# Graph convolutions and a mixture of experts: the preamble that sorts edges into windows, rebuilt, and the rows' weight product in steps

## The diff under test

- Source and destination are packed in int32 (destination times 3200 plus source), and stored from SBUF eight times, each time shifted by one chunk, to make the tensor of windows. Before, f32 words were stored once and then copied from DRAM to DRAM into overlapping windows.
- The chunk tops come from the destinations alone. ScalarE compares 16 of the 26 chunks with `Sign`, VectorE 10; the count is mended by a constant and a factor of one half.
- The five sets of codes are decoded one by one (the first ahead of strip 0, the others between quads 1, 3, 5 and 8), in f16, and both halves of a set are copied with one instruction.
- The rows' weight product is cut into steps: step i turns tile i, multiplies tile i-1 and splits tile i-2. Two steps stand ahead of strip 0 and 25 are spread over the 14 quads of strips 0 and 1. Strip 0's count product follows strip 1's quads.
- The first weights are loaded first, the other small inputs on GpSimd's queue; statistics, weight scaling and window starts are put in another order on VectorE. The squares of the expert weights come two strips later.

```diff
-            e.dma_start(win_dram, bass.AP(tensor=word_dram.tensor, offset=0, ap=[[CHUNK, NCHUNK], [1, WINDOW]])).then_inc(s_windows, 16)
+            e.wait_ge(s_packed, 1)
+            for k in range(SHIFTS):
+                e.dma_start(bass.AP(tensor=win_dram.tensor, offset=k * (WROWS * WINDOW - CHUNK), ap=[[EROW, EPARTS], [1, EROW]]), packed[:, :]).then_inc(s_windows, 16)
...
+            for c in BY_ACT:
+                if c >= CMP_RING:
+                    e.wait_ge(s_below_used, c - CMP_RING + 1)
+                e.activation(below[0:EPARTS, c % CMP_RING, 0:NG], first_dst[0:EPARTS, :], ACT.Sign, bias=below_cmax[0:EPARTS, c:c + 1]).then_inc(s_below_act, 1)
...
+        def scalar_row_step(e, i):
+            for a in ([0, 1] if i == 0 else [i + 1]):
+                if a < NT:
+                    if a == 0:
+                        e.wait_ge(s_norm, 1)
+                    if a >= 4:
+                        e.wait_ge(s_xturned, a - 3)
+                    e.activation(hbuf[:, a % 4, :], xt[:, a, :], ACT.Identity, bias=nmr_s[:, a:a + 1], scale=rstd_s[:, a:a + 1]).then_inc(s_xn, 1)
+            if 1 <= i <= NT:
+                a = i - 1
                 e.wait_ge(s_xturned, a + 1)
                 if a >= 2:
                     e.wait_ge(s_xprod, a - 1)
-                e.activation(ycol[:, a % 2, :], ps[:, 4, 0:D], ACT.Copy).then_inc(s_xcol, 1)
...
+                e.activation(ycol[:, a % 2, :], ps[:, 3 + a % 2, 0:D], ACT.Copy).then_inc(s_xcol, 1)
+            if i >= 2:
+                a = i - 2
+                e.wait_ge(s_xprod, a + 1)
...
+                e.activation(feat[:, a, 0:D], ps[:, 5 + a % 2, 0:D], ACT.Copy).then_inc(s_feat_high, 1)
...
+        def tensor_row_step(e, i):
+            if i < NT:
+                e.wait_ge(s_xn, i + 1)
+                if i >= 2:
+                    e.wait_ge(s_xcol, i - 1)
+                for fb in range(FB):
+                    ins = e.transpose(ps[:, 3 + i % 2, fb * P:(fb + 1) * P], hbuf[:, i % 4, fb * P:(fb + 1) * P], ident_f[:, :])
+                ins.then_inc(s_xturned, 1)
+            if 1 <= i <= NT:
+                a = i - 1
                 e.wait_ge(s_xcol, a + 1)
                 if a >= 2:
                     e.wait_ge(s_feat, a - 1)
                 for fb in range(FB):
                     ins = e.matmul(ps[:, 5 + a % 2, 0:D], ycol[:, a % 2, fb * P:(fb + 1) * P], gw1T[:, fb, :], start=fb == 0, stop=fb == FB - 1)
                 ins.then_inc(s_xprod, 1)
...
-            tensor_rows(e, 0, EARLY)
+            for i in range(EARLY):
+                tensor_row_step(e, i)
+            tensor_codes(e, 0)
...
+                    if n in CODES_AT:
+                        tensor_codes(e, CODES_AT[n])
+                    if s < 2:
+                        for i in range(*ROW_STEPS[n]):
+                            tensor_row_step(e, i)
+                    else:
                         tensor_strip_part(e, s - 1, qi)
+                if s == 1:
+                    for k in range(NQ):
+                        tensor_strip_part(e, 0, k)
...
+            e.tensor_reduce(cmax[0:EPARTS, :], dst_i[0:EPARTS, :].rearrange("p (c k) -> p c k", k=CHUNK), AX.X, ALU.max).then_inc(vstep, v.one())
+            settle()
+            e.tensor_scalar(below_cmax[0:EPARTS, :], cmax[0:EPARTS, :], -1.0, -0.5, ALU.mult, ALU.add).then_inc(s_cmax, 1)
+            e.wait_ge(s_src, 48)
+            e.scalar_tensor_tensor(out=packed[:, :], in0=dst_i[0:EPARTS, :], scalar=float(NPAD), in1=src_i[0:EPARTS, :],
+                                   op0=ALU.mult, op1=ALU.add).then_inc(s_packed, 1)
...
+            vector_graph_weights(e, v, settle)
+            e.wait_ge(s_x, 48)
             for a in range(NT):
+                if a == 18:
+                    vector_starts(e, v, settle)
+                    vector_weights_out(e)
                 e.bn_stats(bn6[:, a, :], xt[:, a, :]).then_inc(vstep, v.one())
...
+        def vector_codes(e, t, v, settle):
+            cols = slice(t * WINDOW, (t + 1) * WINDOW)
+            e.wait_ge(s_gathered[t], 16)
+            e.tensor_scalar(code_i[0:125, cols], win[0:125, t, :], 7, None, ALU.logical_shift_right).then_inc(vstep, v.one())
+            settle()
+            e.scalar_tensor_tensor(out=place_h[0:125, cols], in0=code_i[0:125, cols], scalar=-float(P), in1=win[0:125, t, :],
+                                   op0=ALU.mult, op1=ALU.add).then_inc(s_codes, 1)
+            e.tensor_scalar(code_f[0:125, cols], code_i[0:125, cols], g5_f[0:125, t:t + 1], -1.0, ALU.subtract, ALU.max).then_inc(vstep, v.one())
+            settle()
+            e.tensor_scalar(code_h[0:125, cols], code_f[0:125, cols], float(P - 1), None, ALU.min).then_inc(s_codes, 1)
+            for k, dstT in enumerate((placeT, codeT)):
+                e.wait_ge(s_codes_turned, 2 * (t + 1))
+                e.tensor_copy(dstT[:, t * 125:(t + 1) * 125, :].rearrange("p g r -> p r g"),
+                              bank_h(2)[:, 2 * k * P:2 * (k + 1) * P].rearrange("p (r g) -> p r g", r=2)[:, :, 0:125]).then_inc(s_codes_out, 1)
+            if t == 0:
+                e.wait_ge(s_codes_out, 2)
```

More of the change, by code:

```diff
@@ L55, in gnn_moe_kernel @@
     EREST = E - EFULL * EROW
+    SHIFTS = WINDOW // CHUNK
+    WROWS = NCHUNK // SHIFTS + 1
+    BY_ACT = [c for c in range(CH_ROW) if c % 8 not in (0, 3, 6)]
+    assert 96 < EFULL < P - 1 and NCHUNK % SHIFTS == 0 and (P - EFULL - 1) * EROW >= WINDOW
     assert N == NG * GROUP and NG == NS * STRIP_GROUPS and SROWS == 125 and EPARTS * EROW > E
@@ L74, in gnn_moe_kernel @@
         word_dram = nc.dram_tensor("edge_words", [NCHUNK * CHUNK + WINDOW], F32, kind="Internal").ap()
-        win_dram = nc.dram_tensor("windows", [NCHUNK, WINDOW], F32, kind="Internal").ap()
+        win_dram = nc.dram_tensor("windows", [SHIFTS * WROWS, WINDOW], I32, kind="Internal").ap()
         SENT = 2 * D + 2 * NE
@@ L111, in gnn_moe_kernel @@
         start_u = sb("start_u", [P, NG // 125], U32)
-        cmax = stT[:, 1, 1, 0:CH_ROW]
+        cmax, below_cmax = stT[:, 1, 1, 0:CH_ROW], stT[:, 1, 1, 32:32 + CH_ROW]
+        start_r, start_k, start_q = [stT[:, 1, 1, 64 + 8 * k:64 + 8 * k + NG // 125].bitcast(I32) for k in range(3)]
+        half_h = stT[:, 1, 1, 96:97].bitcast(F16)[:, 0:1]
         work = sb("work", [P, 4, D], F32)
@@ L196, in gnn_moe_kernel @@
         below = blk_f[:, 0:CMP_RING * CMP_ROW // 2].bitcast(F16).rearrange("p (k g) -> p k g", k=CMP_RING)
[L197 to L201, removed]
+        EDGES_AT = CMP_RING * CMP_ROW // 2
+        first_dst = blk_f[:, EDGES_AT + 3 * EROW + WINDOW:EDGES_AT + 3 * EROW + WINDOW + NG]
+        first_dst_i = flat[:, 0:NG].bitcast(I32)
+        src_i = blk_f[:, EDGES_AT:EDGES_AT + EROW].bitcast(I32)
+        dst_i = blk_f[:, EDGES_AT + EROW:EDGES_AT + 2 * EROW].bitcast(I32)
+        packed = blk_f[:, EDGES_AT + 2 * EROW:EDGES_AT + 3 * EROW].bitcast(I32)
+        word_f = blk_f[:, EDGES_AT:EDGES_AT + EROW]
         spare_f = region[:, SPARE:].bitcast(F32)
@@ L230, in gnn_moe_kernel @@
         assert SPARE + 2 * 4 * H <= NE * EW
-        code_f = flat[:, 0:W5]
-        place_f = stT[:, :, :, :].rearrange("p a b c -> p (a b c)")[:, 0:W5]
-        EDGE_COLS = -(-NCHUNK * CHUNK // P)
+        place_h, code_h = [stT[:, :, :, :].rearrange("p a b c -> p (a b c)")[:, k * W5 // 2:(k + 1) * W5 // 2].bitcast(F16) for k in range(2)]
         TRIO = 3
-        assert EDGE_COLS % TRIO == 0 and P * EDGE_COLS <= NCHUNK * CHUNK + WINDOW
+        EDGE_COLS = -(-NCHUNK * CHUNK // P // TRIO) * TRIO
+        assert E <= P * EDGE_COLS <= NCHUNK * CHUNK + WINDOW
         g_words, g_place, g_dst, g_all, g_code = [blk_f[:, k * EDGE_COLS:(k + 1) * EDGE_COLS] for k in range(5)]
@@ L309, in gnn_moe_kernel @@
         s_scattered = [sig(f"results_scattered_{b}") for b in range(4)]
-        s_back = [[sig(f"rows_back_{c}_{k}") for k in range(len(OUTS) + 1)] for c in range(TOP)]
+        s_back = [sig(f"rows_back_{k}") for k in range(len(OUTS) + 1)]
         s_done, s_out = sig("rows_added"), sig("out_stored")
@@ L316, in gnn_moe_kernel @@
         TILES = [(b0, b0 + bn) for b0, bn in BLOCKS]
-        EARLY = 6
-        ROW_SHARES = [(EARLY + (NT - EARLY) * q // NQ, EARLY + (NT - EARLY) * (q + 1) // NQ) for q in range(NQ)]
+        EARLY = 2
+        ROW_STEPS = [(EARLY + (NT + 2 - EARLY) * q // (2 * NQ), EARLY + (NT + 2 - EARLY) * (q + 1) // (2 * NQ)) for q in range(2 * NQ)]
+        CODES_AT = {1: 1, 3: 2, 5: 3, NQ + 1: 4}
         QUAD_BANKS = (0, 1, 7)
@@ L483, in sync_program @@
             e.wait_ge(s_words_stored, 32)
-            e.dma_start(win_dram, bass.AP(tensor=word_dram.tensor, offset=0, ap=[[CHUNK, NCHUNK], [1, WINDOW]])).then_inc(s_windows, 16)
             e.wait_ge(s_zeros, 1)
-            e.wait_ge(s_gathered, 16 * (NG // 125))
+            for t in range(NG // 125):
+                e.wait_ge(s_gathered[t], 16)
             e.dma_start(shared_dram[COUNTS:].rearrange("(p k c) -> p k c", p=P, c=ZW),
@@ L648, in scalar_program @@
```

(156 more changed lines are left out.)

112 lines of the change are left out of this document (49 added, 63 removed).

## The program it belongs to

```python
edge_index = jnp.stack([src, dst])          # 103125 edges, sorted by dst; 3125 nodes of 256 features
x = x + gnn(layernorm(x), W1, b1, W2, b2, prelu_a, edge_index)
x = x + ffn(layernorm(x), ...)              # 8 experts, top 2 of each node, gelu, 256 -> 512 -> 256

def hypergraph_conv(x, hei, W, b):          # gnn: twice this, prelu behind each, x added before the last
    src, he = hei
    xw = x @ W.T
    edge_feat = 1 / deg(he) * segment_sum(xw[src], he)
    return 1 / deg(src) * segment_sum(edge_feat[he], src) + b
```

## Baseline

| | before |
|---|---|
| median time, us | 1179.93 |
| profiled execution: time / span, us | 1180.88 / 1179.1 |
| TensorE matmul busy, us (share) | 996.4 (85%) |
| VectorE busy, us (share) | 646.1 (55%) |
| ScalarE busy, us (share) | 386.8 (33%) |
| mean granted TensorE clock, share of full | 0.917 |

### Its profile

How to read it: one execution, slowest core, us unless ns; L and a number is a source line. 1 busy time by engine, 2 the same in 40 slices (tenths; PEclk the granted TensorE clock), 3 DMA queues, 4 the chain that set the end, 5 groups by cost and what they waited for, 6 DMA issues and landing times. The chain is left out here.

```text
span 1179.1 us, 22095 instructions
## 1 busy us (share of the span) xinstructions
PE 996.4 (85%) x8361; PEld 783.5 (66%) x8361; DVE 646.1 (55%) x1699; ACT 386.8 (33%) x688; POOL 246.2 (21%) x290
## 2 busy tenths in 40 slices
PE   4355679999999979999999999999997199999940
PEld 4233458888889868888788884555565067777730
DVE  5642148888888705646300000466677757777737
ACT  1123347787777620111100001222233123333310
POOL 0200000000000001111000000245456446666510
PEclk9995579999999989999999999999987589999975
DMA  7620015555453367787444472636543222222246
GB/s 233 232 103 1 0 74 194 222 222 217 194 202 156 157 228 250 254 283 258 187 157 149 140 253 83 211 118 198 176 150 135 81 65 83 83 83 84 83 131 227
DMA packets 98948, 187.38 MB, mean 159 GB/s; under 512 B 7504, under 2 KB 75122, under 8 KB 98583
## 3 DMA queue, kind: packets, MB, share of 16 engines
q1 hardware_dynamic: 75873, 125.23, 29.9%
q0 software_dynamic: 18016, 55.73, 13.7%
q10 hardware_dynamic: 4950, 4.93, 1.4%
HBM read 112.40 MB, written 76.79 MB: 160 GB/s over the span
## 5 line engine op out<-in xcount | busy, mean ns | idle before, releaser
L924 PE MATMUL ps<-region 128*128 128x257 f16 x1250 | 165.6, 273 | 0.0
L950 PE MATMUL ps<-ef,blocks 125*128 125x257 f16 x1250 | 141.5, 275 | 7.4 <-DMA blocks<-counts_dst_side 7.4
L969 PE MATMUL ps<-blocks,ef 125*128 125x512 f16 (+2 forms) x700 | 143.1, 366 | 1.1 <-DVE ef L1326 1.1
L887 PE MATMUL ps<-region 128*128 128x256 f16 x1250 | 140.1, 274 | 2.0 <-issue 2.0
L950 PEld LDWEIGHTS ps<-ef,blocks 125*128 125x128 f16 x1250 | 122.9, 98 | 26.0 <-issue 7.6
L887 PEld LDWEIGHTS ps<-region 128*128 128x128 f16 x1250 | 122.8, 98 | 19.3 <-issue 2.2
L647 ACT ACTIVATE region<-ps 128x500 f16<-128x500 f32 (+1 forms) x175 | 95.6, 546 | 89.1 <-PE ps L864 87.6
L924 PEld LDWEIGHTS ps<-region 128*128 128x128 f16 x1250 | 115.0, 98 | 12.1
L864 PE MATMUL ps<-blocks 128*128 128x125 f16 x1250 | 102.6, 222 | 21.3 <-DVE blocks L1190 19.0
L969 PEld LDWEIGHTS ps<-blocks,ef 125*128 125x128 f16 x700 | 69.4, 100 | 68.8 <-issue 4.2
L864 PEld LDWEIGHTS ps<-blocks 128*128 128x128 f16 x1250 | 85.1, 99 | 37.3 <-DVE blocks L1190 33.4
(11 more groups left out here) (238 smaller groups left out, 1254.0 us busy)
## 6 DMA issues: line engine op xcount, KB each, us to landing
ounts_src_side_then_rows<-region SPq DMA_DIRECT2D x25, 800.0 KB, 3.3
counts_dst_side<-region SPq DMA_DIRECT2D x25, 800.0 KB, 3.3
region<-ounts_src_side_then_rows SPq DMA_DIRECT2D x25, 800.0 KB, 4.4
blocks<-counts_dst_side SPq DMA_DIRECT2D x10, 1664.0 KB, 8.7
stage<-L_ffn_W POOLq DMA_DIRECT2D x32, 512.0 KB, 4.7
blocks<-counts_dst_side SPq DMA_DIRECT2D x10, 1536.0 KB, 6.4
weights_split<-region POOLq DMA_DIRECT2D x16, 512.0 KB, 5.7
region<-weights_split POOLq DMA_DIRECT2D x16, 512.0 KB, 5.5
```

The lines of the kernel that those rows point to most:

```text
L887: ins = e.matmul(ps[:, bank, 0:D], counts[:, a, :], feat[:, a, part * LOW:part * LOW + D], start=a == 0 and part == 0, stop=a == NT - 1 an ...
L924: ins = e.matmul(ps[:, 4 + s % 2, 0:n], counts[:, a, :], feat[:, a, at:at + n], start=a == 0 and at == 0, stop=a == NT - 1 and at == LOW, ...
L950: ins = e.matmul(ps[:, node_bank(b0 + k), 0:n], blocks[0:SROWS, h % 3, s - s0, k * P:(k + 1) * P], ef[0:SROWS, s, at:at + n], start=s == 0 ...
L969: ins = e.matmul(ps[:, 2 * (n % 2) + fb, 0:w], ef[0:SROWS, s, part * LOW + fb * P:part * LOW + (fb + 1) * P], blocks[0:SROWS, h % 3, s - s ...
```

## On the chip

| | before | after |
|---|---|---|
| median time, us | 1178.54 | 1127.28 (1125.80 to 1129.08) |
| profiled execution: time / span, us | 1180.88 / 1179.1 | 1125.80 / 1123.9 |
| TensorE matmul busy, us (share) | 996.4 (85%) | 971.8 (86%) |
| VectorE busy, us (share) | 646.1 (55%) | 638.8 (57%) |
| ScalarE busy, us (share) | 386.8 (33%) | 394.4 (35%) |

A forecast was written before the change was run, and what follows sets the result against it. Bound by a serial chain ahead of TensorE, not arithmetic: first one-hot near 40 us, strips 0 and 1 ending near 123, products near 373 instead of 419; keeping 43 of 46 us gave 1137 us, range 1122 to 1157.

The forecast's parts named there:

- The mechanism of the forecast: Ahead of TensorE: shortening the serial chain and pipelining the row steps ends the products near 373 us instead of 419.
- Early products and the decoding of all sets hold back the first one-hot: VectorE ahead of strip 0: without waiting for five sets and six rows, the first one-hot comes near 40 us, before 80.2.
- Strips 0 and 1 take 83 us from the first one-hot: Strips 0 and 1: row steps 55 us, quads' products 9, ScalarE 11, code sets 8; end near 123 us.
- The price of 1.81 us for a row's product: TensorE's row steps: 1.81 us of product and 0.69 of transposes, pipelined about 2.2 us a row, 55 in all.
- ScalarE's share of the compares mostly frees VectorE: Counting: it stays bound by TensorE's 130 products, 14.0 us, so ScalarE's compares mainly relieve VectorE.
- Four code sets between the quads take 8 us: Strips 0 and 1: decoding four code sets between quads adds 8 us.
- The windows are written without the second trip through DRAM: Ahead of the gathers: windows need no second DRAM tensor; part of the removed wait, with no size of its own.
- Behind strips 0 and 1 only one strip falls away: Dense stretch: 253.6 us less one strip of 10.3 plus 7 for strip 0's products gives 250.3.
- Strongest case for the other side: Strips 0 and 1: serial row steps at 3.35 us, first one-hot at 65, 1178 us; within 1% had chance 0.04.

## Afterwards

### Why the prediction was right, and where its sum was off

The new kernel takes 1127.3 us, 51.3 less than before. **The main cause is the rows' weight product in steps over strips 0 and 1.** With these steps alone, in the kernel before, the time was 1143.5 us, 35.2 less; with everything else of the change and the old serial row routine it was 1162.9 us, 15.8 less. The two parts add up to the whole. The mechanism of the forecast held, a shorter chain ahead of TensorE and pipelined rows; its total came near because a price set too high stood beside a wait left out. ("One-hot" below is VectorE's compare that makes a group's one-hot matrices, "strip product" the product of a strip's counts with the features.)

- *Early products and the decoding of all sets hold back the first one-hot; it would come near 40 us.* Right: it came at 43.3 instead of 80.2. But this number misleads when taken for the gain. With the old row routine kept and nothing done ahead of strip 0 the first one-hot came at 42.0, and the time fell only 15.8 us, because the tiles that had been done ahead were then done inside the strip (106 us from the first one-hot to the first strip product, against 87 before). Work that moves behind a milestone makes the milestone early and not the end.
- *Strips 0 and 1 take 83 us from the first one-hot, to 123: 55 for 25 row steps at 2.2 us of TensorE, 9 for the quads' own products, 11 for ScalarE ahead of the products, 8 for four code sets.* This sum was mis-sized, and it is why 1137 us was forecast instead of 1127. Strip 2 began at 114.3, after 71.0 us. In this stretch the rows' transposes and products took 42.7 us and not 55; the quads' products took 9.0, the transposes of the code sets 2.6, and TensorE waited 12.3 us for ScalarE's copies. It also waited 9.4 us for one-hots of VectorE, a wait that the sum leaves out. (The durations overlap: TensorE was busy 48.2 us.) The two waits in the trace of the new kernel (who waited for whom: us in total, times, longest):

```profile
PE ps L839 <- ACT ycol L741: 12.3, 13, 1.2
PE ps L889 <- DVE blocks L1223: 9.4, 10, 2.2
```

- *The price of 1.81 us for a row's product.* It was read from the old serial routine. The matmuls of the rows' product, first before and then in the new kernel (min/median/max ns of one; the program issues two for a row, and the trace shows four):

```profile
L807 PE MATMUL ps<-gw1T,ycol x100: 631/634/634, 51.0 to 163.9; 128*128 128x256 f32 x100
```

```profile
L839 PE MATMUL ps<-gw1T,ycol x100: 379/382/796, 40.0 to 113.1; 128*128 128x256 f32 x100
```

In the dense stretches a row's four take 1.03 us; the mean of one is 471 ns, since some stretches stay slow. So the steps raise TensorE's rate as well as overlapping the engines, which the prediction did not see: it called the kernel bound by a chain and not by its arithmetic. With the serial routine kept and only its waits filled by idle products, the median fell from 634 to 380 ns and the time from 1162.9 to 1145.7 us. So of the 35.6 us between the old routine and the new steps in the new kernel, at least 17.2 are to be had through the rate alone; up to 18.4 are the overlap and the spreading over 14 quads. The durations point to a like share. Behind the first one-hot, the rows' transposes and products took 62.5 us for 25 tiles in the old routine and 42.7 us in the steps, which have 24 products and the transposes of 23 tiles left there. How the rate's share divides exactly stays open, since filler takes time of its own.

- *ScalarE's share of the compares mostly frees VectorE; counting stays bound by TensorE's products.* Right: with all compares on VectorE those 130 products again took 14.0 us and ended at 29.3 instead of 29.1, but the starts of the windows came 5.6 us later, and the time was 6.0 us longer.
- *Four code sets between the quads take 8 us.* Too much. A quad with a set decoded beside it took 5.8 us in the mean and one without 5.6, about 1 us for the four. Decoding all five ahead of strip 0 cost 12.0 us and gave nothing back between the quads (73.5 us from the first one-hot to the first strip product, against 71.6); part of that last difference is a clock that stood longer at 1.2 GHz.
- *The windows are written without the second trip through DRAM.* True, and worth little: put back, it cost 3.1 us. The gather came 8.2 us later, but statistics and row steps covered most of it.
- *Behind strips 0 and 1 only one strip falls away and 7 us of strip 0's products are added: 250.3 us to the last strip product.* Right: it took 249.9 us (114.3 to 364.2), and from there to the end 759.7 us against 760.2 before.
- *Strongest case for the other side: row steps stay serial because of program order, and slow window stores hold the first one-hot at 65 us.* Neither came. The first gather started at 30.2, right behind the starts of the windows (29.7), and not behind the stores. The steps' products follow at 1.2 us when two stand together, and wait for a copy of ScalarE mainly behind a quad. Timeline of the new kernel:

```profile
76.99 1.13 PE L839 MATMUL ps<-gw1T,ycol 128*128 128x256 f32 x4 [0.90 <-ACT ycol L741]
...
77.95 0.38 PE L831 MATMUL ps<-ident_f,ybuf 128*128 128x128 f32 x2
...
78.17 1.03 PE L839 MATMUL ps<-gw1T,ycol 128*128 128x256 f32 x4
...
80.24 0.63 PE L889 MATMUL ps<-blocks 128*128 128x125 f16 x8 [1.04 <-DVE blocks L1223]
...
82.30 1.13 PE L839 MATMUL ps<-gw1T,ycol 128*128 128x256 f32 x4 [1.21 <-ACT ycol L741]
```

The first product starts at 76.99 and the second at 78.17; the third waits 1.2 us for ScalarE, which first copies the quad and normalises the next tile.

### What to carry to other kernels

A duration read from a serial loop with waits holds for that loop: pipelining can make TensorE's instructions themselves faster (here f32 products of 634 ns became 382 in the median and 471 in the mean), so take the price from the same instruction in a dense stretch, or give both sums. An earlier milestone is not a gain until it is clear what was moved behind it: here the first one-hot was 38 us earlier at a gain of 16. And undoing one part in the new kernel and doing the other alone in the old one tells in two runs whether the parts add up.

### What the runs showed of the hardware

**The granted clock of the first stretches was not what the products ran at.** The windows of the kernel before, busy time of each engine and then PEclk:

```profile
50.00:75.00 25.00, 15.93 (x44) 10.73 (x44) 8.62 (x18) 6.62 (x16) 0.00 (x0) 1.00 0.72 254
...
100.00:125.00 25.00, 15.54 (x51) 10.40 (x51) 4.75 (x10) 7.84 (x18) 0.00 (x0) 0.50 0.00 0
```

A granted clock of 1.00 is 2.4 GHz and 0.50 is 1.2 GHz, yet a row's four f32 matmuls took the same in both. Timeline of the kernel before:

```profile
54.33 1.91 PE L807 MATMUL ps<-gw1T,ycol 128*128 128x256 f32 x4
...
108.97 1.91 PE L807 MATMUL ps<-gw1T,ycol 128*128 128x256 f32 x4
```

In the new kernel four such matmuls take 1.13 us at 76.99, where 1.00 is granted, and about 2 us in the short stretches at 0.50. The clock records in the traces explain it: the first one is a rise to 1.00, at 89.6 us in the kernel before and at 50.3 in the new one, and the windows write 1.00 wherever there is no record. So by the durations TensorE ran at 1.2 GHz in the rows' work ahead of that rise, and the mean granted clocks of the page (0.917 and 0.94) read too high. The 14.0 us of counting products, without a break, did not end this state in the new kernel: the four f32 transposes right behind them (29.01) take 1.20 us, where two take 0.38 at 77.95. The new kernel's windows, around the first recorded fall:

```profile
54.00:56.00 2.00, 0.86 (x10) 0.63 (x10) 0.70 (x2) 0.56 (x2) 0.00 (x0) 1.00 0.99 348
56.00:58.00 2.00, 1.16 (x4) 0.96 (x5) 0.42 (x1) 1.82 (x6) 0.00 (x0) 0.79 0.99 349
58.00:60.00 2.00, 2.00 (x7) 1.63 (x6) 0.92 (x2) 0.38 (x1) 0.00 (x0) 0.50 0.98 348
60.00:62.00 2.00, 1.64 (x12) 0.64 (x11) 1.88 (x6) 0.57 (x2) 0.00 (x0) 0.86 0.59 208
62.00:64.00 2.00, 1.69 (x10) 1.30 (x11) 1.18 (x3) 1.81 (x7) 0.00 (x0) 1.00 0.05 12
```

The clock falls behind a stretch in which TensorE waited (0.86 us busy of 2) and is back at 1.00 behind one in which it worked without a break. The Trainium skill, page "TensorE: Matmul & The Clock Gate", section "Part 1: The HAM clock gate", says that the throttled state is the default and activity releases it, and it warns that the trace's records of the gate can be unreliable. With the first this case's traces agree: 1.91 us ahead of the first rise, and 1.13 once the work is denser. An unreliable record no run here shows: around the falls and rises of the new kernel up to 114 us the durations change with the records, and what misleads is the 1.00 written ahead of the first one.

**The f16 filler shows both levels.** In the kernel with the waits filled, timeline:

```profile
86.26 1.02 PE L847 MATMUL ps<-ident_h 128*128 128x128 f16 x8
...
88.57 0.61 PE L847 MATMUL ps<-ident_h 128*128 128x128 f16 x8
```

At 86.26 the granted clock is 0.50, at 88.57 it is 1.00. With 315 and 219 ns for the last one (the longest and the median of that line), eight start (1.02 - 0.315) / 7 = 101 ns and (0.61 - 0.219) / 7 = 56 ns apart.
